# First block's values by 32-column parts of the array, the mask in 64 by 64 pieces, q scaled inside the exponentials

**Trace summary.** One profiled execution on the slowest core, in us unless ns is written; L12 is line 12 of the kernel. 1 busy time (PEld: TensorE's weight loads), 2 busy tenths in 40 slices (PEclk: granted clock), 3 DMA queues, 4 the chain that ended last, 5 costly groups with the idle time before them and its releaser, 6 DMA issues.

```text
span 1093.1 us, 22033 instructions
## 1 busy us (share of the span) xinstructions
PE 1001.0 (92%) x8344; PEld 749.4 (69%) x8344; DVE 815.3 (75%) x2204; ACT 721.1 (66%) x1978; POOL 626.0 (57%) x408
## 2 busy tenths in 40 slices
PE   5988999898999889998999988999899978999887
PEld 3975775567787557666788666667578855667566
DVE  5378789688657987787774878886875578877786
ACT  4436669867654567878864476788776455877783
POOL 5136857766433766678541485686642257675582
PEclk9999999999999999999999999999999998999999
DMA  6000000000000010000000100000000000010000
GB/s 183 2 1 21 25 6 10 21 11 11 1 16 11 20 25 12 11 11 11 16 7 1 30 10 21 11 20 12 10 1 21 1 1 21 1 31 1 11 21 20
DMA packets 16361, 18.45 MB, mean 17 GB/s; under 512 B 4437, under 2 KB 11393, under 8 KB 16257
## 3 DMA queue, kind: packets, MB, share of 16 engines
q1 hardware_dynamic: 16257, 17.06, 5.9%
HBM read 6.56 MB, written 2.10 MB: 8 GB/s over the span
## 4 chain that ended last, share of the span: by engine, by line
PE 55%; DVE 22%; ACT 17%; issue 3%; POOL 2%; DMA 1%; SPq 1%; POOLq 0%; ACTq 0%; DVEq 0%
ACT ta L466 9%; PE ps L866 8%; PE ps L878 8%; PE ps L798 6%; PE ps L1009 5%; PE ps L856 5%; PE ps L816 4%; PE ps L952 4%; DVE ta L678 3%; DVE nmax L685 2%; DVE tb L663 2%; PE ps L936 2%; DVE st L555 2%; DVE ss L669 2%; PE ps L1022 2%
## 5 line engine op out<-in xcount | busy, mean ns | idle before, releaser
L466 ACT ACTIVATE ta<-ps,nmax 128x128 f32<-128x128 f32 x512 | 180.4, 381 | 55.6 <-DVE nmax L685 55.2
L330 POOL TENSOR_TENSOR rstd<-arg,halfpow 128x2 f32<-128x2 f32 x96 | 73.0, 760 | 229.3 <-DVE arg L564 138.0
L361 POOL TENSOR_TENSOR ta<-ta,rsm 128x512 f32<-128x512 f32 x128 | 149.0, 1173 | 93.8 <-DVE rsm L690 93.5
L354 POOL TENSOR_TENSOR rn<-ss,halfpow 128x16 f32<-128x16 f32 x64 | 195.7, 3059 | 7.3 <-DVE ss L670 5.5
L878 PE MATMUL ps<-wqkv_s,xT 128*128 128x512 f32 x384 | 188.6, 618 | 8.0 <-DVE tb L663 5.4
L350 POOL TENSOR_TENSOR ta<-ta,tb 128x1024 f32<-128x1024 f32 x64 | 152.6, 2384 | 69.5 <-DVE tb L663 69.5
L866 PEld LDWEIGHTS ps<-vone,ta 128*128 128x128 f32 x1024 | 122.9, 194 | 16.9 <-ACT ta L416 9.5
L866 PE MATMUL ps<-vone,ta 128*128 128x65 f32 x1024 | 125.9, 275 | 4.3 <-ACT ta L416 4.2
L878 PEld LDWEIGHTS ps<-wqkv_s,xT 128*128 128x128 f32 x384 | 68.0, 194 | 70.3 <-issue 54.0
L798 PE MATMUL ps<-ident,ta 128*128 128x128 f32 x672 | 97.3, 281 | 20.2 <-DVE ta L678 17.7
L416 ACT ACTIVATE ta<-ps 128x512 f32<-128x512 f32 x128 | 71.7, 606 | 62.7 <-PE ps L856 62.6
(11 more groups left out here) (109 smaller groups left out, 2002.0 us busy)
## 6 DMA issues: line engine op xcount, KB each, us to landing
tb<-tb SPq DMA_DIRECT2D x64, 128.0 KB, 2.3
xin<-in_L_attn_x_dram SPq DMA_DIRECT2D x16, 128.0 KB, 2.1
out_dram<-x SPq DMA_DIRECT2D x16, 128.0 KB, 1.8
wqkv_s<-in_L_ffn_wqkv_dram SPq DMA_DIRECT2D x2, 768.0 KB, 8.0
w_raw<-in_L_ffn_w_dram SPq DMA_DIRECT2D x1, 682.0 KB
wo_s<-in_L_ffn_wo_dram SPq DMA_DIRECT2D x1, 512.0 KB, 9.7
wq_s<-in_L_attn_Wq_dram SPq DMA_DIRECT2D x1, 256.0 KB, 2.9
wout_s<-in_L_attn_Wout_dram SPq DMA_DIRECT2D x1, 256.0 KB, 3.4
```

The lines of the kernel that those rows point to most:

```text
L354: pool.tensor_tensor(rn[s][:, t, :], ss[s][:, t, :], halfpow[:, 0:2 * HEADS], ALU.pow).then_inc(rn_ready[s], 1)
L361: pool.tensor_tensor(probs, probs, rsm[s][:, t, e, :].unsqueeze(2).broadcast_to([P, PAIRS, P]), ALU.mult).then_inc(pn_ready[s], 1)
L466: ins = act.activation(pb[s][:, t, e, c, :], BK[:, e, cols(c)], ACT.Exp, bias=nmax[s][:, t, e, c:c + 1], accum_out=psm[s][:, t, e, c:c + 1])
```

**Timings so far.**

- median of 3 runs: 1094.53 us (1092.38 to 1095.14)
- the profiled execution's own time: 1094.92 us
- its span in the trace: 1093.1 us
- TensorE, matmul records: 1001.0 us busy (92%), 8344 instructions
- VectorE: 815.3 us busy (75%)
- ScalarE: 721.1 us busy (66%)
- GpSimd: 626.0 us busy (57%)
- chain that ended last: TensorE 55%, VectorE 22%, ScalarE 17%, GpSimd 2%, issue 3%
- mean granted TensorE clock: 0.984
- longest waits of TensorE, summed: for q and k normed by VectorE (L678) 17.7 us; for y of a norm 12.6 us; for k in SBUF before the mask 10.1 us

**Task.**

```python
# first block: 8 heads of q, one k and one v for all
q = l2norm(q) * rs; k = l2norm(k) * rs
sim = einsum('bhid,bjd->bhij', q, k)            # 256 x 256 per head
attn = softmax(sim); out = einsum('bhij,bjd->bhid', attn, v)
x = x + layernorm(layer_norm(out @ Wout))
# two layers, each:
q, k, v = split(shift_token(x) @ wqkv, 3)       # 8 heads of 64
q = l2norm(q) * qs; k = l2norm(k) * ksc
q, k = rotary_xpos(q, k)
sim = einsum('bhwid,bhwjd->bhwij', bq * 8, bk)  # windows of 64 queries, 128 keys
sim = where((i < j) | (i > j + 64) | (j == -1), -max, sim)
out = einsum('bhwij,bhwjd->bhwid', softmax(sim), bv)
x = x + out @ wo
x = x + gated_ffn(x)
```

**Change tried.**

1. First block. Before, for each pair of heads, the probabilities were the stationary operand (128 by 128) and v with a column of ones the moving one (65 columns); the sums came out beside the values, VectorE divided, and eight transposes and two evictions turned the result. After, v is the stationary operand in pieces of 32 columns, one for each of four heads, with the output in its own 32 partitions, and the probabilities of four heads move (256 columns each); a third set with ones gives the sums. The output is already transposed. The sums are copied, transposed (two transposes), inverted, copied in repeated form, transposed again, and multiplied into the values: twice for a sequence, not four times. The output weights are loaded in another order to fit, in four loads.
2. Local layers. The mask is added by four matmuls of 64 by 64 for each tile where two of 128 by 128 did it; the scores of tile 0 are made in 64 by 64 pieces as those of tile 1 were. Only k is multiplied by its inverse norm; q's inverse norm is the scale of the exponentials, and the negated maxima are multiplied by it. Squares, rotary products, the sum of the two products and the squared norms go by q and k apart. The lower bound on squared norms is taken by a reduction over pairs.
3. The order of the streams' steps (`TURNS`) is another on every engine.

```diff
+                def four_heads(g):
+                    pe.wait_ge(p_sb[s], p_sb.at(k, 4 * g + 3))
+                    for a in range(3):
+                        to = BK[:, 0, a * TOK:(a + 1) * TOK] if a < 2 else BK[:, 1, 0:TOK]
+                        for b in range(TILES):
+                            held = v1[s][:, b, 32 * a:32 * a + 32] if a < 2 else ones[:, :]
+                            for n in range(PAIRS):
+                                ins = pe.matmul(to[32 * n:32 * n + 32, :], held,
+                                                pa[s][:, n // 2, n % 2, b, :],
+                                                start=(b == 0), stop=(b == TILES - 1))
+                    ins.then_inc(ao_ps[s], 1)
...
-                        for e in range(2):
-                            yield
-                            pe.wait_ge(p_sb[s], p_sb.at(k, 2 * c + e))
+                        if c % 2:
+                            yield
+                            four_heads(c // 2)
+                            yield
+                            pe.wait_ge(su_sb[s], su_sb.at(k, 3 * (c // 2)))
                             for t in range(TILES):
-                                to = (2 * t + e) * P
-                                for b in range(TILES):
-                                    ins = pe.matmul(BK[:, 0, to:to + DH + 1],
-                                                    pa[s][:, c % 2, e, b, cols(t)],
-                                                    vone[s][:, b, :], start=(b == 0), stop=(b == TILES - 1))
-                        ins.then_inc(ao_ps[s], 1)
-                    yield
-                    pe.wait_ge(ao_sb[s], ao_sb.at(k, PAIRS - 1))
-                    for t in range(TILES):
-                        transposes(BK[:, 1 - t, :], o[s][:, t, :]).then_inc(oT_ps[s], 1)
-                    yield from out_projection(0, wout_s, 1)
+                                ins = pe.transpose(BK[:, 1, TOK + t * P:TOK + (t + 1) * P], sums[s][:, cols(t)],
+                                                   ident[:, :])
+                            ins.then_inc(ao_ps[s], 1)
+                            yield
+                            pe.wait_ge(su_sb[s], su_sb.at(k, 3 * (c // 2) + 2))
+                            for t in range(TILES):
+                                ins = pe.transpose(BK[:, 1, cols(t)], repeated[s][:, t, :, :].rearrange("p h n -> p (h n)"), ident[:, :])
+                            ins.then_inc(ao_ps[s], 1)
+                    yield from out_projection(0, wout_s.rearrange("p g a n -> p (g a) n"), 1)
...
# ScalarE, after the exponentials of four heads
+                        if c % 2:
+                            yield
+                            act.wait_ge(ao_ps[s], ao_ps.at(k, 3 * (c // 2)))
+                            act.activation(sums[s], BK[:, 1, 0:TOK], copy).then_inc(su_sb[s], 1)
+                            act.activation(oT[s][:, c - 1:c + 1, :], BK[:, 0, :].rearrange("p (a n) -> p a n", a=2),
+                                           copy).then_inc(su_sb[s], 1)
+                            yield
+                            act.wait_ge(ao_sb[s], ao_sb.at(k, c - 1))
+                            act.activation(repeated[s], rsm[s][:, :, c // 2, :].unsqueeze(3).broadcast_to(
+                                [P, TILES, PAIRS, 32]), copy).then_inc(su_sb[s], 1)
...
# TensorE, local layers
                         for e in range(2):
-                            pe.matmul(BK[:, e, :].rearrange("p (c n) -> p c n", c=PAIRS), identb[:, :],
-                                      maskb[:, t, :].unsqueeze(1).broadcast_to([P, PAIRS, P]),
-                                      start=True, stop=False)
+                            for w in range(2):
+                                first = 0 if t == 0 and w == 0 else 1
+                                pe.matmul(BK[half(w), e, :].rearrange("p (c n) -> p c n", c=PAIRS),
+                                          identw[half(e), :],
+                                          maskb[half(e), first, :].unsqueeze(1).broadcast_to([WINDOW, PAIRS, P]),
+                                          start=True, stop=False)
...
# ScalarE, exponentials of the local layers
                                 ins = act.activation(pb[s][:, t, e, c, :], BK[:, e, cols(c)], ACT.Exp,
                                                      bias=nmax[s][:, t, e, c:c + 1],
+                                                     scale=rn[s][:, t, 2 * c + e:2 * c + e + 1],
                                                      accum_out=psm[s][:, t, e, c:c + 1])
...
# VectorE, local layers
-                            by_head(qk[s][:, t, :]), by_head(t1[s][:, t, :]),
-                            rn[s][:, t, :].unsqueeze(2).broadcast_to([P, 2 * HEADS, DH]),
+                            by_head(qk[s][:, t, INNER:2 * INNER]), by_head(t1[s][:, t, INNER:2 * INNER]),
+                            rn[s][:, t, HEADS:2 * HEADS].unsqueeze(2).broadcast_to([P, HEADS, DH]),
...
+                        dve.tensor_tensor(nmax[s][:, t, e, :], nmax[s][:, t, e, :], q_norms(t, e),
+                                          ALU.mult).then_inc(mx_ready[s], 1)
```

More of the change, by code:

```diff
@@ L55, in shape_constants @@
     rot = rot.reshape(TILES, P, 2, 2, DH).transpose(1, 0, 2, 3, 4)
-    i, j = np.arange(TOK).reshape(TILES, P, 1), np.arange(P).reshape(1, 1, P)
-    first_key = np.where(i < P, 0, i // WINDOW * WINDOW - WINDOW)
-    j = j + first_key
+    i, j = np.arange(P).reshape(2, WINDOW, 1), np.arange(P).reshape(1, 1, P)
     mask = np.where((i < j) | (i > j + WINDOW), NEG, 0.0).astype(np.float32)
+    mask = np.concatenate([mask, mask], axis=1)
     shift = np.zeros((P, P), np.float32)
@@ L141, in sandwich_kernel @@
         kvs = [b[:, 0, 0:TILES * 2 * DH].rearrange("p (t n) -> p t n", t=TILES) for b in tb]
-        vone = per_stream(lambda s: sb(f"vone{s}", [P, TILES, DH + 1]))
-        o = [b[:, 1, :].rearrange("p (t n) -> p t n", t=TILES) for b in tb]
+        v1 = per_stream(lambda s: sb(f"v1_{s}", [P, TILES, DH]))
         sq = tc
+        sums = [c[:, 0:TOK] for c in tc]
+        repeated = [c[:, TOK:2 * TOK].rearrange("p (t h n) -> p t h n", t=TILES, h=PAIRS) for c in tc]
         pT = [c[:, 0:2 * INNER].rearrange("p (e c n) -> p e c n", e=2, c=PAIRS) for c in tc]
@@ L215, in sandwich_kernel, with qkv_at, part_at @@
         hid_sb = Signal("hidden_ready", NCH * DEPTH)
[L218 to L222, removed]
+        def qkv_at(l, t, part):
+            return 3 + 6 * l + (4 + t if part == 2 else 2 * t + part)
+        def part_at(l, t, part):
+            return 2 * (l * TILES + t) + part
         def turned_at(l, t, part):
-            return 3 + 2 * (l * TILES + t) + part
+            return 3 + part_at(l, t, part)
         def score_at(l, t, e):
@@ L255, in _ @@
                 sp.dma_start(xin[s][:, :, :], x_v[s]).then_inc(s_ld[s], 16)
-            load(wout_s[:, :, :], Wout.rearrange("(c p) n -> p c n", p=P), s_lr)
+            for g in range(2):
+                for a in range(2):
+                    load(wout_s[:, g, a, :], Wout.rearrange("(g h a d) n -> g a h d n", g=2, h=PAIRS, a=2)[g, a], s_lr)
             load(outg[:, :], out_norm_g.partition_broadcast(P), s_lr)
@@ L347, in layer_attention @@
                         j = l * TILES + t
-                        yield
-                        pool.wait_ge(qk_t[s], qk_t.at(k, j))
-                        pool.tensor_tensor(t1[s][:, t, :], t1[s][:, t, :], t2[s][:, t, :],
-                                           ALU.add).then_inc(qk_rot[s], 1)
+                        for part in range(2):
+                            yield
+                            pool.wait_ge(qk_t[s], qk_t.at(k, part_at(l, t, part)))
+                            this = slice(part * INNER, (part + 1) * INNER)
+                            pool.tensor_tensor(t1[s][:, t, this], t1[s][:, t, this], t2[s][:, t, this],
+                                               ALU.add).then_inc(qk_rot[s], 1)
                         yield
                         pool.wait_ge(ss_ready[s], ss_ready.at(k, TILES + j))
-                        pool.tensor_tensor(rn[s][:, t, :], ss[s][:, t, :], halfpow[:, 0:2 * HEADS],
+                        pool.tensor_tensor(rn[s][:, t, :], sm[s][:, t, :], halfpow[:, 0:2 * HEADS],
                                            ALU.pow).then_inc(rn_ready[s], 1)
@@ L430, in layer_attention @@
                         act.wait_ge(s_lq, 16 * FIRST_LOADS)
-                        act.activation(identb[:, :], ident[:, :], copy).then_inc(s_wb, 1)
+                        for e in range(2):
+                            act.activation(identw[half(e), :], ident[half(e), half(e)], copy).then_inc(s_wb, 1)
                     yield
@@ L438, in layer_attention @@
                     for t in range(TILES):
-                        j = l * TILES + t
-                        yield
[L441 to L450, removed]
+                        for part in range(2):
```

(113 more changed lines are left out.)

193 lines of the change are left out of this document (103 added, 90 removed).

**Effect.** The kernel now needs 3.9% less time.

The kernel after takes 1052.27 us (median of 4 runs, 1051.55 to 1053.83) against 1094.84 us (4 runs, 1092.38 to 1097.22) for the kernel before in the same comparison: a ratio of 0.9613, 95% interval 0.9589 to 0.9637, 42.6 us less. The profiled execution took 1052.27 us, its span in the trace is 1050.5 us.

The account below looks back on a forecast made before the run. TensorE, 1001 of 1093 us busy, was taken to bound the kernel, its idle time staying; 1094.5 less 25 (values) less 20 (mask) gave about 1050 us, 1026 to 1076 in 8 of 10 cases.

Parts of the forecast that it names:

- The values of the first block: First block's values on TensorE: four parts of 32 columns run side by side, 101 us instead of 125.9, 25 us less.
- The feared case: First block's values: only two parts run together, 1536 records take 201 us, kernel about 1150 us; slower overall given 0.09.
- The transposes: First block on TensorE: the eight transposes removed and the eight added cancel.
- The mask and the scores: Local layers on TensorE: mask in 64 sets takes 20 us instead of 39.4, 20 us less; scores of tile 0 level.
- TensorE's idle time taken to stay: Whole kernel: the 92 us in which TensorE idles stay, so the sum is taken on its busy time.
- the wait for normed q and k: TensorE's 17.7 us wait may shorten, as q's transposes start earlier.
- the longer round trip of the sums: First block: sums, transposes and inverses take a longer round trip, which may add as much as the shorter wait saves.
- ScalarE, forecast at some 30 us more: ScalarE gains perhaps 30 us of copies, stays well below TensorE and does not enter the sum.
- VectorE "well below TensorE, so neither enters the sum": VectorE loses half of 82 us, wins some back in small products and reductions, and stays out of the sum.

**Why the prediction came out right, and which of its premises did not hold.**

The prediction was 1050 us (1026 to 1076); 1052.3 us was measured. The main cause of the gain is less work on TensorE: its busy time fell by 45.1 us and the time by 42.6 us. With that work alone given back to the new kernel (values, mask and scores made as before, everything else new) it took 1091.7 us against 1091.3 us for the old one.

**The values of the first block, forecast at 25 us less.** The step was that four matmuls that hold 32 columns of weights each run side by side, as pairs of 64 columns were seen to. They do: 1536 records took 95.1 us, 62 ns each against 258 ns for a record of as many columns over the whole array. The row of the values fell by 30.8 us (125.9 to 95.1), of which some 7 us come from making four heads in one step and not from the new form. With the old form put back alone, TensorE's busy time rose by 25.7 us, very near the forecast, and the time by 2.7 points of ratio, about 30 us. The feared case, two parts at a time and 1150 us, did not occur.

**The transposes, forecast to cancel.** Their number did, their time did not: 16.8 us became 24.7 us, as the new ones stand two and two between round trips (0.44 us for two), where the old ones could stand eight in a row (1.04 us).

**The mask and the scores, forecast at 20 and 0 us less.** The mask gave 12.8 us (39.4 to 26.6; a set of four pieces took 416 ns, not the 308 of one whole matmul), the scores another 6.3 us (74.3 to 68.0), together 19.1 us. With both put back alone TensorE's busy time rose by 16.3 us and the time by 1.7 points, about 18 us. So the mask was forecast too high and the scores too low, and the two misses nearly cancelled: that is luck.

**TensorE's idle time taken to stay.** It did, at 92.1 and 94.6 us, though no reason was given why it should. The two terms put back add up within the noise: 2.7 and 1.7 points alone, 3.9 together, where 4.4 would be the sum and the four ratios leave about 0.6 points of play. The forecast had the wait for normed q and k shorter and the longer round trip of the sums paying it back. The wait did shorten, 17.7 to 8.5 us. But the transposes of the round trip wait only 2.4 us; what grew were the waits for ScalarE's exponentials, from 7.8 to 18.5 us (13.8 + 4.7).

**ScalarE, forecast at some 30 us more.** It gained 67.5 us. The forecast counted copies and left out that the exponentials get dearer with q's inverse norm as their scale: 48.8 us of the 67.5. ScalarE was no term of the sum, so this did not move the number; whether the dearer exponentials made the longer waits for them was not tested.

**VectorE "well below TensorE, so neither enters the sum".** This premise failed, though the sum did not need it to hold. At 75% busy VectorE had little slack. One extra product of 512 columns in each tile, which nobody waits for, brought the new kernel from 1052.3 to 1085.5 us, and to 1100.0 us when it also delayed k; TensorE's idle time rose from 94.6 to 118.3 and 129.5 us with no matmul more, and its busy time by 12.7 and 15.0 us at a lower granted clock (0.976 and 0.972, against 0.983). (The clock is TensorE's, a mean over the execution.)

The other way round, the mask and scores in pieces, put alone into the old kernel with its heavier VectorE, took 20.8 us of work from TensorE and brought only 7.1 us (1092.65 to 1085.59); 10.8 us of it came back as idle time. So for mask and scores a removed us of TensorE's work was worth about one us in the new kernel by the medians, and a third to a half of one in the old (1.7 points of ratio against 0.6; by the spans of the two profiled executions alone it is 0.6 us against 0.5, and the first of these was the fastest of its four). The values were not tried alone in the old one.

The gain is that of TensorE's work; that nearly all of it was cashed needed the rest of the change, which by itself brought nothing. The right number thus rested in part on luck: a sum over one engine with the idle time taken to stay, while the same change made room for it. Had the 45.1 us been worth a third each, the kernel would have ended near 1080 us (an estimate from those two figures), outside the forecast range. That the 26.5 us less on VectorE made the room is likely but not shown.

**What stays open.** Which piece of the rest makes room for the gain (q's product gone from VectorE, the finer steps, or the new orders) was not separated: the kernel with q's product as a true part of the path again was not built, and the extra product that was measured brings VectorE to 851 us, more than the 815 us of the old kernel. Its price is thus not that of undoing the part, only a proof that more load on VectorE costs time.

**What to carry to other kernels.**

When streams run in one fixed order, 92% busy on one engine does not make the others free: test whether the second engine matters by giving it a product that nobody reads. A matmul that moves few columns over a fully held array (here 65, at 123 ns a record where 128 columns took 131 ns) is worth turning round, so that the narrow operand is held in pieces of 32 columns and several run side by side; the records of the kernel before show whether pairs do. Count the transposes' neighbours too: the same number costs more when they stand apart.

**What the runs showed of the hardware that was not expected.**

A scale from SBUF makes an exponential dearer. The 512 exponentials on 128 by 128 took 381 ns each with a bias from SBUF and a constant scale, 476 ns with both from SBUF (470 to 476 in the kernels with the scale, 380 and 381 in the two without). The Trainium skill, ScalarE: Activation LUTs, section What ACT_TABLE_LOAD costs, says that each pointer operand of one value per partition adds about 93 ns; these traces agree, at 90 to 95 ns.

Four column parts reached a factor of 258 / 62 = 4.2 over one record on the whole array. Part of this is the yardstick. By the projection of q, k and v in the kernel before the factor is 4.0, for it took 491 ns for 512 columns, so 246 ns for 256 (TensorE by line and shape, kernel before):

```profile
L878 PE MATMUL ps<-wqkv_s,xT 128*128 128x512 f32 x384 | 188.6, 618 | 8.0 <-DVE tb L663 5.4 <-ACT xT L435 2.1
```

The Trainium skill, TensorE: Matmul & The Clock Gate, section Measured speedup vs the span model, gives 2.38 for three column parts. It has no row for four, and no kernel here has three.

A product with both inputs in SBUF has no fixed price on VectorE: it can take twice as long when GpSimd works on tiles of the same size beside it. The view of one line in the kernel after gives the least, median and longest time of k's product with its inverse norm (L701, 512 columns) in ns:

```profile
L701 DVE TENSOR_TENSOR ta<-ta,rn x64: 647/682/1760, 84.4 to 1015.3; 128x512 f32<-128x512 f32 x64
```

Its mean is 811 ns, and where two such products stood one behind the other, the second took 1067 and 1075 ns in the mean and the first 799 and 808, whichever of the two came second. The timelines of VectorE and GpSimd (POOL) show what goes with the long ones, here for the new kernel with an extra, unread product of q (L702) ahead of k's (L705); start us, length us. A pair beside a GpSimd power of 128 by 16 takes 0.68 and 0.69 us:

```profile
84.34 0.68 DVE L702 TENSOR_TENSOR spare<-ta,rn 128x512 f32<-128x512 f32 x1
84.94 0.69 DVE L705 TENSOR_TENSOR ta<-ta,rn 128x512 f32<-128x512 f32 x1
83.69 2.91 POOL L369 TENSOR_TENSOR rn<-sm,halfpow 128x16 f32<-128x16 f32 x1 [0.81 <-DVE sm L697]
```

A pair beside two GpSimd products of 128 by 512 takes 1.45 and 1.52 us:

```profile
104.97 1.45 DVE L702 TENSOR_TENSOR spare<-ta,rn 128x512 f32<-128x512 f32 x1
106.34 1.52 DVE L705 TENSOR_TENSOR ta<-ta,rn 128x512 f32<-128x512 f32 x1
104.83 2.48 POOL L376 TENSOR_TENSOR ta<-ta,rsm 128x512 f32<-128x512 f32 x2 [0.64 <-DVE rsm L724]
```

It holds for all 64 products of k in this kernel, each the second of its pair: the 28 that run at any moment beside a GpSimd sum or product of 128 by 512 take 1522 to 1759 ns, the 36 others at most 710 ns. In the kernel after, the 26 of the 64 products of k with none of these beside them take at most 693 ns, and all 14 that take 843 ns or more have one; the other 24 have one for part of their time and stay below 790 ns. So VectorE's busy time in these kernels holds time spent beside GpSimd, and the extra product cost 62 to 64 us of it where 64 products at 0.69 us would have been 44. Why the two slow each other down, no run here shows.
